# The router logits as 8 rows by 512 tokens, and the rank products behind the third group's value products

## The chip, the cores and the metric

The kernel runs on one core of a Trainium2 chip. Its time is the device time of one execution, in microseconds (us). Several executions are timed, and one more is recorded by the hardware profiler. Engines: PE is TensorE's matmuls, PEld its weight loads, DVE is VectorE, ACT is ScalarE, POOL is GpSimd, SP issues transfers. TensorE's granted clock is given as a share of its full 2.4 GHz: 1.00 is 2.4, 0.50 is 1.2 GHz.

## The reference

The input is 8 images of 16x32 places with 256 channels, 4096 tokens in all. Three parts follow one another: a bilinear attention over rows and columns with a batch norm, a causal attention of 16 heads of 16, and a mixture of 8 experts of which each token takes the best two. The part around the change is the routing:

```python
t = t + attn(ln(t))                                   # 8 batches of 512 tokens
xf = ln(t).reshape(T, 256)
router_probs = sigmoid(xf @ router_w.T)               # T x 8
top_w, sel = top_k(router_probs, 2)
top_w = top_w / (top_w.sum(-1, keepdims=True) + 1e-20)
y = square(relu(xf @ W1[e])) @ W2[e]                  # for each expert e
out = sum over the two chosen experts of y * top_w
return t + out
```

## The kernel before

Three programs run one after the other: the convolution part, the attention part with the routing, and the experts. The change lies in the second (`attention_program`).

There the work is a pipeline over the 8 batches of 512 tokens (128 partitions x 4 tiles of tokens). Step b runs from -2 to 8. In step b the batch b goes through its scores, exponentials and value products ("attends"), the batch f = b - 1 is finished (division, output projection, residual, norm, logits, routing), the values of batch n = b + 1 are made, and tokens, norm, queries and keys of batch m = b + 2 are made. Each step has 40 slots (`NSC`, counted by k). In a slot TensorE computes one unit of scores (L1120) into one of two PSUM banks `sc` and about one matrix of row maxima for the next batch (L1096) into one of three banks `mx`; ScalarE takes the exponential of the unit (L649); VectorE reduces the maxima (L768, L771). All other work of an engine is hung behind a slot by a table `after_unit`, one for each engine; the order inside a slot is that of the code. Every engine runs its own instructions strictly in this order, and semaphores hold it where data or a bank is missing.

What the routing of tile f does in step b, before the change:

- TensorE, k = 33: `route` (L1162) computes the logits as tokens by experts. For each of 4 tiles and 2 halves of the channels, a 128x128 piece of `xfT` is loaded as weights and the 8 columns of the router weights `rwT` stream through, into `pm[0][:, 0:32]`.
- ScalarE, k = 33: the exponential of the negative logits, 128x32, into `rprob` (L715).
- VectorE, k = 34 and 36: `pick_best` (L807) for the best and the second expert: a sigmoid from the exponential, then the largest, a mask, and a tie break. The first call is `pick0`, the second `pick1`; the latter raises `pick_sb`.
- TensorE, k = 37: `rank` (L1170) counts with five small products of ones and `pick` how many tokens ahead chose the same expert. It waits for `pick_sb`.
- TensorE, k = 38: `weigh` for group 2 ("weigh2", L1124): value products of a quarter of the heads, 32 instructions. Groups 0 and 1 stand at k = 11 and 24, group 3 at k = 2 of the next step.
- VectorE, k = 37: the division of group 1 of the heads (`divide1`); k = 38: `place_rows` (L826), which takes the ranks, works out the row of each token in its expert's list, raises `slot_sb`, and raises `tok_col` for the indirect transfers of POOL (`scatter`, L590).

Then the next step starts on TensorE with the values (`values_of`, L1070), the unit k = 0, and `out2`, the transposes of group 2 of the heads into `pm[0]`, which must not overwrite the ranks:

```python
if k == after_unit["out2"] and finishes:
    after(pe, slot_sb, 2 * f)
    ...
    out_tokens(f, 2, pm[0])
```

The banks `pm[0]` and `pm[1]` are used in turn by nearly all of this work. `yT` holds the batch-normed input of batch m from k = 2 to k = 5.

Of the kernel before, what the change touches and what calls it, by code (L numbers as in the profile page):

```python
# [20 lines left out]
ALU = mybir.AluOpType  # L21
ACT = mybir.ActivationFunctionType
AX = mybir.AxisListType

P = 128
B, T, N, D = 8, 16, 32, 256
S = T * N
ST = S // P
DC = D // P
# [3 lines left out]
E, W, TOPK = 8, 256, 2  # L33
# [29 lines left out]
def after(eng, sem, count):  # L63

    if isinstance(count, int) and count <= 0:
        return
    eng.wait_ge(sem, count)
# [261 lines left out]
def attention_program(nc, io, keep):  # L329
# [6 lines left out]
    res, ident = keep["res"], keep["ident"]  # L336
    with ExitStack() as ctx:
# [3 lines left out]
        def sem(name):  # L341
            return ctx.enter_context(nc.semaphore(name))
# [6 lines left out]
        yT = sb("yT", [P, DC, S])  # L349
# [29 lines left out]

        xf = xh  # L380
        xfT = attT

        cum, best, tokid = keep["cum"], keep["best"], keep["tokid"]
        rprob, left, tied = (keep["stats"][:, i * ST * E:(i + 1) * ST * E].rearrange("p (t e) -> p t e", t=ST) for i in range(3))
# [4 lines left out]
        place = sb("place", [P, TOPK, ST, E])  # L389
# [13 lines left out]
        tok_done, xhT_done, qk_done, v_done = (sem(n) for n in ("tok_done", "xhT_done", "qk_done", "v_done"))  # L403
        max_done, sc_done, pv_done = (sem(n) for n in ("max_done", "sc_done", "pv_done"))
        o_done, attT_done, wo_done, xfT_done = (sem(n) for n in ("o_done", "attT_done", "wo_done", "xfT_done"))
        lg_done = sem("lg_done")

        bn_step, yT_sb, tok_sb, ln_step, xh_sb = (sem(n) for n in ("bn_step", "yT_sb", "tok_sb", "ln_step", "xh_sb"))
        xhT_sb, hi_sb, lo_sb, v_sb, max_sb = (sem(n) for n in ("xhT_sb", "hi_sb", "lo_sb", "v_sb", "max_sb"))
# [220 lines left out]
        def _(act):  # L630
# [30 lines left out]
            def step(b, p, finishes, attends, values, makes):  # L661
                f, n, m = b - 1, b + 1, b + 2
                for k in range(NSC):
# [47 lines left out]
                                           ).then_inc(spare_set, 1)  # L711
                    if k == after_unit["logits"] and finishes:
                        act.wait_ge(lg_done, f + 1)
                        after(act, pick_sb, f)
                        act.activation(rprob.rearrange("p t e -> p (t e)"), pm[0][:, 0:ST * E], ACT.Exp, scale=-1.0  # L715
                                       ).then_inc(lg_sb, 1)
                    if k == after_unit["out2"] and attends:
                        out_T(b, 2)

# [5 lines left out]
        def _(dve):  # L725
# [1 line left out]
            after_unit = dict(batch_norm=2, divide2=2, stats0=8, stats1=9, moments=10, divide3=6, norm0=12, norm1=13,  # L727
                              norm_low=20, residual0=15, residual1=16, fstats0=17, fstats1=18,
                              fmoments=19, divide0=22, fnorm0=23, fnorm1=24, queries0=24, queries1=24,
                              keys0=31, keys1=32, pick0=34, pick1=36, divide1=37, place=38)  # L730

            for c in range(DC):
                dve.bn_aggr(cmv[:, c, :], keep["stats"][:].rearrange("p (b c s) -> p c b s", c=DC, s=6)[:, c]).then_inc(bn_step, 1)
# [62 lines left out]
            routed = [0]  # L796

            def then(ins):

                routed[0] += 1  # L800
                ins.then_inc(route, 1)
                dve.wait_ge(route, routed[0])
# [4 lines left out]
            def pick_best(f, k):  # L807
                src = left if k else rprob
                top = best[:, k]
                if k == 0:  # L810
                    dve.wait_ge(lg_sb, f + 1)
                    then(dve.tensor_scalar(rprob, rprob, 1.0, None, ALU.add))
                    then(dve.reciprocal(rprob, rprob))
                    after(dve, rank_done, f)
                then(dve.tensor_reduce(top, src[:], AX.X, ALU.max))
                then(dve.tensor_tensor(tied, src[:], over_e(top), ALU.is_equal))
                then(dve.tensor_tensor(tied, tied, keep["first"][:].unsqueeze(1).broadcast_to([P, ST, E]), ALU.mult))
                then(dve.tensor_reduce(lead[:], tied, AX.X, ALU.max))
                ins = dve.tensor_tensor(pick[:, k], tied, over_e(lead[:]), ALU.is_equal)
                if k == 0:  # L820
                    then(ins)
                    then(dve.scalar_tensor_tensor(left, pick[:, 0], -2.0, rprob, ALU.mult, ALU.add))
                else:
                    ins.then_inc(pick_sb, 1)
# [187 lines left out]
        def _(pe):  # L1012

            after_unit = dict(out2=0, weigh3=2, values0=3, tokens=5, out3=6, weigh0=11, att=10, project0=14,
                              project1=16, norm=18, out0=22, queries0=22, queries1=23, weigh1=24,
                              routed=27, keys0=29, keys1=30, logits=33, out1=35, rank=37, weigh2=38)
            pe.wait_ge(mask_sb, 1 + TOPK)
            pe.wait_ge(route_set, 1)

# [117 lines left out]
            def out_tokens(b, g, bank):  # L1137

                pe.wait_ge(oT_sb, NG * b + g + 1)
                turn(bank, lambda i: oT[:, i * P:(i + 1) * P], ST).then_inc(o_done, 1)  # L1140
# [20 lines left out]

            def route(f):  # L1162
                pe.wait_ge(xfT_sb, DC * (f + 1))
                for i in range(ST):
                    for d in range(DC):
                        mm = pe.matmul(pm[0][:, i * E:(i + 1) * E], xfT[:, d, i * P:(i + 1) * P], keep["rwT"][:, d, :],
                                       start=(d == 0), stop=(d == DC - 1))
                mm.then_inc(lg_done, 1)

            def rank(f):  # L1170

# [10 lines left out]
            def step(b, p, finishes, attends, values, makes):  # L1182
# [3 lines left out]
                for k in range(NSC):  # L1186
# [70 lines left out]
                    if k == after_unit["logits"] and finishes:  # L1257
                        if makes:
                            pe.wait_ge(lo_sb, 2 * DC * m + DC + 1)
                        route(f)  # L1260
                    if k == after_unit["out1"] and attends:
                        if makes:
                            pe.wait_ge(lo_sb, 2 * DC * (m + 1))
                        else:
                            pe.wait_ge(xfT_sb, DC * b)
                        out_tokens(b, 1, pm[1])
                    if k == after_unit["rank"] and finishes:
                        rank(f)
                    if k == after_unit["weigh2"] and attends:
                        weigh(b, p, 2)  # L1270

            run(pe, step)
            pe.wait_ge(cum_sb, B)
# [265 lines left out]
```

## Time and profile before

| | us |
|---|---|
| median of 3 runs | 950.99 |
| lowest, highest | 949.22, 951.19 |
| the profiled execution | 955.04 |
| its span, from first to last instruction | 953.3 |
| TensorE busy | 794.5 |
| VectorE busy | 547.4 |
| ScalarE busy | 348.1 |
| GpSimd busy | 309.5 |
| mean granted clock of TensorE | 0.858 |

Times in the rows further down are those of the profiled execution, counted from the start of its span. The attention part runs from about 112 to 715 us. Matmuls are pipelined and their ends are modelled, so the start of the next instruction tells more than the end of one. A "wait" row says how long an engine stood idle ahead of an instruction, and which instruction's result ended the wait.

### The profile page before, as it was taken

Reading aid. Unit: us, or ns where it says so; the run is one execution under the profiler, and the core shown is the slowest. Engines: PE = TensorE matmul, PEld = TensorE weight load, DVE = VectorE, ACT = ScalarE, POOL = GpSimd, SP = SyncE. Lnnn points to the kernel's source line nnn. Section 1 sums busy time; section 2 is a strip of 40 time slices with the busy share of each in tenths; the row PEclk is TensorE's granted clock in tenths of the full one; section 3 lists DMA queues with packets and bytes.
Section 4 is the critical chain, followed back from the end, with each engine's and each line's share of the span. In section 5 each row is a group of like instructions: output and inputs, shape, how many; then the busy total and the mean of one; then the engine's idle time right before and its main releaser. Section 6 shows DMA issues by size and latency. Waiting matters only on the chain. (4 is left out here: it accounts for less than half of the span.)

```text
span 953.3 us, 15109 instructions
## 1 busy us (share of the span) xinstructions
PE 794.5 (83%) x4705; PEld 550.3 (58%) x4705; DVE 547.4 (57%) x1528; ACT 348.1 (37%) x681; POOL 309.5 (32%) x371
## 2 busy tenths in 40 slices
PE   6999467989998998998989989987840599989994
PEld 5888344555555655665555556544430477767773
DVE  1444526676587686876876866753233255545552
ACT  2223020055454553553545535544410133323331
POOL 5414100021121542434414414444333244424442
PEclk9999775688897997997989979879665699989998
DMA  7310055552704524436145145015016465645551
GB/s 252 95 45 22 0 65 68 73 63 35 100 2 68 113 55 71 78 69 113 46 68 112 35 63 107 24 45 201 23 45 222 135 173 172 169 117 154 155 165 52
DMA packets 53579, 87.54 MB, mean 92 GB/s; under 512 B 9887, under 2 KB 24479, under 8 KB 53248
## 3 DMA queue, kind: packets, MB, share of 16 engines
q1 hardware_dynamic: 44000, 62.45, 31.5%
q0 software_dynamic: 8352, 22.04, 7.7%
q10 hardware_dynamic: 1152, 2.11, 0.7%
q8 instruction: 39, 0.64, 0.3%
q14 instruction: 36, 0.29, 0.1%
HBM read 30.93 MB, written 30.87 MB: 65 GB/s over the span
## 5 line engine op out<-in xcount | busy, mean ns | idle before, releaser
L649 ACT ACTIVATE prob<-sc 128x512 f32<-128x512 f32 x320 | 183.8, 599 | 207.2 <-PE sc L1120 204.4
L768 DVE CUSTOM_DVE_ANT_0 mx<-mx,causal_row 128x512 f32<-128x512 f32 (+1 forms) x256 | 156.0, 636 | 74.7 <-PE mx L1096 73.7
L1096 PE MATMUL mx<-kst,qst 48*128 48x256 f32 (+3 forms) x512 | 170.8, 414 | 15.2 <-DMA kst<-kh 7.1
L587 POOL TENSOR_SCALAR_AFFINE_SELECT prob<-prob 128x512 f32<-128x512 f32 x128 | 79.5, 634 | 319.2 <-ACT prob L649 318.7
L1120 PE MATMUL sc<-qst,kst 50*128 50x128 f32 (+3 forms) x512 | 150.8, 391 | 16.1 <-ACT prob L649 15.8
L1120 PEld LDWEIGHTS sc<-qst,kst 50*128 50x128 f32 x512 | 80.8, 210 | 72.3 <-ACT prob L649 34.8
L1096 PEld LDWEIGHTS mx<-kst,qst 48*128 48x128 f32 x512 | 89.5, 204 | 32.6 <-DVE rmax L768 17.8
L771 DVE TENSOR_REDUCE rmax<-mx 128x2 f32<-128x512 f32 x96 | 65.3, 688 | 56.6 <-PE mx L1100 54.4
L1132 PE MATMUL pv<-prob,val 128*32 128x512 f32 (+3 forms) x1024 | 94.4, 519 | 0.0
L1447 PE MATMUL yp<-w,sqT 128*128 x312 | 87.7, 404 | 6.1 <-DVE sqT L1386 4.2
L1391 DVE TENSOR_TENSOR sq<-hid 128x256 f32<-128x256 f32 x78 | 33.2, 425 | 95.0 <-ACT hid L1377 95.0
L1437 PE MATMUL hp<-w,xgT 128*128 x312 | 83.2, 390 | 0.0
L597 POOL DMA_INDIRECT rows_dram<-xhm,sloti x64 | 63.2, 987 | 31.6 <-issue 17.5
L1447 PEld LDWEIGHTS yp<-w,sqT 128*128 128x128 f32 x312 | 54.1, 192 | 31.6 <-issue 25.7
L1372 ACT ACTIVATE xgT<-xp 128x256 f32<-128x256 f32 x78 | 30.0, 384 | 109.2 <-PE xp L1423 109.2
L1132 PEld LDWEIGHTS pv<-prob,val 128*32 128x32 f32 x1024 | 33.8, 126 | 58.8 <-issue 53.0
L1423 PE MATMUL xp<-ident,xg 128*128 128x128 f32 x156 | 30.9, 281 | 33.4 <-DMA xg<-rows_dram 33.4
L1359 POOL DMA_INDIRECT rows_dram<-y,xg x39 | 37.2, 955 | 65.9 <-DVE y L1404 65.9
L1362 POOL DMA_INDIRECT out_dram<-y,xg x39 | 38.4, 983 | 60.5 <-DVE y L1404 59.3
L1437 PEld LDWEIGHTS hp<-w,xgT 128*128 128x128 f32 x312 | 54.7, 196 | 4.4
L1377 ACT ACTIVATE hid<-hp 128x256 f32<-128x256 f32 x78 | 30.0, 384 | 60.6 <-PE hp L1437 60.6
L1404 DVE SCALAR_TENSOR_TENSOR y<-yp,xg 128x256 f32<-128x256 f32 x78 | 37.8, 484 | 21.6 <-PE yp L1447 14.9
(184 smaller groups left out, 1319.2 us busy)
## 6 DMA issues: line engine op xcount, KB each, us to landing
xg<-rows_dram SPq DMA_DIRECT2D x39, 258.0 KB, 2.8
xg<-rows_dram SPq DMA_DIRECT2D x78, 129.0 KB, 2.2
qst<-qh SPq DMA_DIRECT2D x64, 128.0 KB, 4.3
kst<-kh SPq DMA_DIRECT2D x64, 128.0 KB, 4.6
xs<-xT_dram SPq DMA_DIRECT2D x8, 512.0 KB, 3.8
qst<-ql SPq DMA_DIRECT2D x32, 128.0 KB, 4.9
kst<-kl SPq DMA_DIRECT2D x32, 128.0 KB, 4.9
w<-w_dram SPq DMA_DIRECT2D x2, 2048.0 KB, 10.9
```

The costliest lines, as they stand in the source:

```text
L587: pool.affine_select(out=blk, in_=blk, compare_op=ALU.is_ge, fill=0.0, base=0, pattern=[[0, GH], [1, P]], channel_multiplier=-1).then_inc( ...
L597: pool.indirect_dma_start(keep["halves"], bass.IndirectOffsetOnAxis(ap=sloti[f % 2][:, k, i:i + 1], axis=0), xhm[:, i, k * META:k * META + ...
L649: act.activation(dst, src, ACT.Exp, scale=HD ** -0.5).then_inc(exp_sb, 1)
L768: dve.tensor_tensor_reduce(mx[at % 3][:, 0:w], mx[at % 3][:, 0:w], causal_row[:, S - w:S], 1.0, NEG, ALU.add, ALU.max, rmax[:, i, half, co ...
L771: dve.tensor_reduce(rmax[:, i, half, col:col + m], mx[at % 3][:, 0:m * w].rearrange("p (h w) -> p h w", w=w), AX.X, ALU.max).then_inc(max_ ...
L1096: mm = pe.matmul(bank[:, k * w:(k + 1) * w], stacked(qst[p], v + k, KROWS, i * P, (i + 1) * P), stacked(kst[p], v + k, KROWS, 0, w), start ...
L1120: mm = pe.matmul(bank[:, at:at + S - t * P], stacked(kst[p], v, SROWS, t * P, (t + 1) * P), stacked(qst[p], v, SROWS, t * P, S), start=Tru ...
L1132: mm = pe.matmul(pv[VW * k:VW * (k + 1), t * P:S], val[p][:, t, h * VSTEP:h * VSTEP + VW], prob[:, h % (2 * GH), key_at[t]:key_at[t] + S - ...
L1362: pool.indirect_dma_start(io["out"], bass.IndirectOffsetOnAxis(ap=xg[r][:, D:D + 1].bitcast(U32), axis=0), y[s % YRING][:, META:DW], None, ...
L1404: dve.scalar_tensor_tensor(y[j % YRING][:, META:DW], YP[j % 2][:, 0:D], share, xg[r][:, DW + META:2 * DW], ALU.mult, ALU.add).then_inc(y_s ...
L1437: mm = pe.matmul(HP[j % 2][:, 0:W], xgT[j % 2][:, c, :], w1[:, c, bass.ds(held.get(j) * W, W)], start=(c == 0), stop=(c == DC - 1))
L1447: mm = pe.matmul(YP[j % 2][:, 0:D], sqT[j % 2][:, c, :], w2[:, bass.ds(held.get(j), 1), c, :].rearrange("p e d -> p (e d)"), start=(c == 0 ...
```

## The change

The logits are computed the other way round: the 8 columns of `rwT` are the weights, and 512 tokens stream through, once for each half of the channels, into 8 partitions of `pm[0]`. ScalarE takes the exponential there, 8x512, into 8 rows of `yT`. At k = 35 TensorE turns these into token rows with four transposes (`route_tokens`), back into `pm[0][:, 0:32]`. VectorE reads them from there in the first operation of `pick0`. In VectorE's table `pick0` goes from k = 34 to 36, `pick1` from 36 to 37, `place` from 38 to 39. On TensorE `rank` goes from k = 37 to 38 and there behind `weigh2`. ScalarE's wait for `pick_sb` is dropped.

```diff
+        lgT = yT[0:E, 0, :]
...
                         act.wait_ge(lg_done, f + 1)
-                        after(act, pick_sb, f)
-                        act.activation(rprob.rearrange("p t e -> p (t e)"), pm[0][:, 0:ST * E], ACT.Exp, scale=-1.0
-                                       ).then_inc(lg_sb, 1)
+                        act.activation(lgT, pm[0][0:E, :], ACT.Exp, scale=-1.0).then_inc(lg_sb, 1)
...
-                              keys0=31, keys1=32, pick0=34, pick1=36, divide1=37, place=38)
+                              keys0=31, keys1=32, pick0=36, pick1=37, divide1=37, place=39)
...
-                    dve.wait_ge(lg_sb, f + 1)
-                    then(dve.tensor_scalar(rprob, rprob, 1.0, None, ALU.add))
+                    dve.wait_ge(lgT_done, f + 1)
+                    then(dve.tensor_scalar(rprob, pm[0][:, 0:ST * E].rearrange("p (t e) -> p t e", t=ST), 1.0, None, ALU.add))
...
-                              routed=27, keys0=29, keys1=30, logits=33, out1=35, rank=37, weigh2=38)
+                              routed=27, keys0=29, keys1=30, logits=33, logit_rows=35, out1=35, rank=38, weigh2=38)
...
             def route(f):
                 pe.wait_ge(xfT_sb, DC * (f + 1))
+                for d in range(DC):
+                    mm = pe.matmul(pm[0][0:E, :], keep["rwT"][:, d, :], xfT[:, d, :], start=(d == 0), stop=(d == DC - 1))
+                mm.then_inc(lg_done, 1)
+
+            def route_tokens(f):
+                pe.wait_ge(lg_sb, f + 1)
                 for i in range(ST):
-                    for d in range(DC):
-                        mm = pe.matmul(pm[0][:, i * E:(i + 1) * E], xfT[:, d, i * P:(i + 1) * P], keep["rwT"][:, d, :],
-                                       start=(d == 0), stop=(d == DC - 1))
-                mm.then_inc(lg_done, 1)
+                    mm = pe.transpose(pm[0][:, i * E:(i + 1) * E], lgT[:, i * P:(i + 1) * P], ident[0:E, 0:E])
+                mm.then_inc(lgT_done, 1)
...
+                    if k == after_unit["logit_rows"] and finishes:
+                        route_tokens(f)
                     if k == after_unit["out1"] and attends:
...
+                    if k == after_unit["weigh2"] and attends:
+                        weigh(b, p, 2)
                     if k == after_unit["rank"] and finishes:
                         rank(f)
-                    if k == after_unit["weigh2"] and attends:
-                        weigh(b, p, 2)
```

## Rows read from the trace of the kernel before

**Rows 1.** The page: TensorE's share, and its clock in 40 slices.

```profile
PE 794.5 (83%) x4705; PEld 550.3 (58%) x4705; DVE 547.4 (57%) x1528; ACT 348.1 (37%) x681; POOL 309.5 (32%) x371
...
PEclk9999775688897997997989979879665699989998
```

**Rows 2.** Waits of TensorE: us in total, times, longest us.

```profile
PE pm L1176 <- DVE pick L819: 19.2, 8, 3.4
```

**Rows 3.** Stretches, logits to `out2`: busy us (instructions) by engine, PEclk, DMA share, GB/s.

```profile
295.96:312.95 16.99, 14.46 (x90) 9.68 (x91) 10.92 (x46) 4.73 (x10) 2.83 (x5) 0.60 0.35 56
...
613.44:629.72 16.28, 12.66 (x79) 8.19 (x79) 11.10 (x49) 4.43 (x10) 2.42 (x4) 0.58 0.01 3
```

**Rows 4.** Stretches, `out2` to the next logits: two of five.

```profile
312.95:360.48 47.53, 43.70 (x322) 27.57 (x320) 37.84 (x103) 26.88 (x50) 21.73 (x28) 1.00 0.43 82
...
441.88:490.50 48.62, 44.92 (x321) 28.61 (x319) 38.06 (x103) 26.87 (x50) 21.25 (x28) 0.96 0.43 80
```

**Rows 5.** Finer stretches of the first: logits, units and wait, two value products.

```profile
295.96:298.96 3.00, 3.00 (x18) 2.98 (x18) 1.82 (x5) 0.67 (x2) 0.64 (x1) 0.61 0.13 43
298.96:304.84 5.88, 3.35 (x16) 2.40 (x17) 4.67 (x20) 2.37 (x5) 1.22 (x2) 0.50 0.87 112
...
306.19:310.48 4.29, 4.29 (x33) 1.38 (x33) 2.62 (x16) 0.39 (x1) 0.00 (x0) 0.52 0.00 0
...
314.61:316.90 2.29, 2.29 (x34) 0.94 (x33) 2.25 (x7) 0.65 (x2) 1.68 (x3) 1.00 1.03 168
```

**Rows 6.** Timeline of TensorE, same stretch: start us, us, work, idle before.

```profile
295.96 3.00 PE L1166 MATMUL pm<-rwT,attT 128*128 128x8 f32 x16 [0.24 <-DVE kl L848]
...
304.84 0.23 PE L1176 MATMUL pm<-pick,before 128*128 128x64 bf16 x1 [2.53 <-DVE pick L819]
...
306.19 4.36 PE L1132 MATMUL pv<-prob,val 128*32 128x512 f32 x32
...
312.95 0.66 PE L1023 MATMUL pm<-ident,oT 128*128 128x128 f32 x4
```

**Rows 7.** Timeline of TensorE in the remainder of the same step.

```profile
326.03 0.60 PE L1108 MATMUL mx<-ident,rmax 128*8 128x128 f32 x4 [0.17 <-DVE rmax L768]
...
332.46 1.99 PE L1153 MATMUL pm<-woT,attT 128*128 128x256 f32 x8
334.38 0.44 PE L1120 MATMUL sc<-qst,kst 50*128 50x384 f32 x1
...
335.03 2.00 PE L1153 MATMUL pm<-woT,attT 128*128 128x256 f32 x8
...
337.90 1.06 PE L1023 MATMUL pm<-ident,xhm 128*128 128x128 f32 x8
```

**Rows 8.** Groups of ScalarE: count, busy us, mean ns, idle before, releaser.

```profile
L649 ACT ACTIVATE prob<-sc 128x512 f32<-128x512 f32 x320 | 183.8, 599 | 207.2 <-PE sc L1120 204.4
...
L715 ACT ACTIVATE stats<-pm 128x32 f32<-128x32 f32 x8 | 1.6, 198 | 20.0 <-PE pm L1166 20.0
```

**Rows 9.** Timeline of VectorE behind the first logits.

```profile
300.37 0.17 DVE L812 TENSOR_SCALAR stats<-stats 128x32 f32<-128x32 f32 x1
...
302.31 0.57 DVE L768 CUSTOM_DVE_ANT_0 mx<-mx,causal_row 128x384 f32<-128x384 f32 x1
...
303.31 0.18 DVE L815 TENSOR_REDUCE best<-stats 128x4 f32<-128x32 f32 x1
...
304.70 0.56 DVE L768 CUSTOM_DVE_ANT_0 mx<-mx,causal_row 128x384 f32<-128x384 f32 x1
...
307.01 0.16 DVE L828 SCALAR_TENSOR_TENSOR total<-best 128x4 f32<-128x4 f32 x1
...
308.65 0.16 DVE L840 TENSOR_SCALAR sloti<-slotf 128x4 uint32<-128x4 f32 x1
```

**Rows 10.** Stretches of tiles 6 and 7, from their logits on.

```profile
671.25:685.03 13.78, 11.85 (x72) 7.93 (x72) 5.28 (x27) 4.75 (x10) 2.49 (x5) 0.60 0.00 1
...
705.81:714.67 8.86, 3.96 (x21) 3.77 (x22) 4.36 (x25) 0.20 (x1) 0.00 (x0) 0.50 0.00 1
```

More of the change, by code:

```diff
@@ L405, in attention_program @@
         o_done, attT_done, wo_done, xfT_done = (sem(n) for n in ("o_done", "attT_done", "wo_done", "xfT_done"))
-        lg_done = sem("lg_done")
+        lg_done, lgT_done = sem("lg_done"), sem("lgT_done")
         bn_step, yT_sb, tok_sb, ln_step, xh_sb = (sem(n) for n in ("bn_step", "yT_sb", "tok_sb", "ln_step", "xh_sb"))
```

## The prediction

> **What bounds the kernel now.** I read the page's engine shares and clock line first, then the waits of TensorE, then stretches of the attention stage cut at the logits, and last the timelines of the engines in one step.
>
> TensorE is busy for 83% of the span and no other engine comes near it, but its granted clock is uneven: the slices of the attention stage read 0.5 to 0.9, those before and after it mostly 0.9 [rows 1]. Of its waits inside that stage the rank products are the largest single one: eight waits for `pick`, 19.2 us [rows 2].
>
> Six of the eight tiles (f = 0 to 5) pass through a full step. From the start of their logits to the transposes `out2` of the next step they take 16.3 to 17.0 us at a mean clock of 0.58 to 0.60; the rest of the step, 47.5 us in the first, runs at 1.00 or 0.96 [rows 3, 4]. The reader is to see that the slow clock sits in one place. The remainder that leads up to the next logits stands at full level [rows 4]. Cut finer, the logits are at 0.61 as a mean over the fall, the units and the wait behind them at 0.50, the value products `weigh2` at 0.52, and the next value products are back at 1.00 [rows 5]. So the clock falls from 2.4 to 1.2 GHz while TensorE does the sixteen 8-column logit matmuls (3.00 us), stays there over 2.53 us of idle time for `pick`, and comes back at the end of `weigh2`. That costs twice: `weigh2` takes 4.29 us where the next value products, of the same 32 instructions, take 2.29 [rows 5, 6]. This stretch is therefore bound by TensorE at half clock, with a wait on VectorE inside it. At full clock it would be bound by VectorE's chain, which is the heart of the sum.
>
> **The change, part by part**, in the step of tile f = 0, with 0 at the start of its logits (295.96 us), at full clock.
>
> *Logits.* Two products replace eight. The listing has two instructions per fp32 product, so 16 instructions become four of 512 columns, 2048 columns in all. The output projection streams 2048 columns in 8 instructions: 332.46 to the next score at 334.38, 1.92 us [rows 7]. At half clock they would take twice that, 3.84, against the old 3.00. End: 1.92.
>
> *Exponential.* It turns from 128x32 (0.198 us) to 8x512. The trace has no ScalarE operation on 8 partitions; the bounds are the old form, 0.20, and 128x512, 0.60 [rows 8]. I take 0.60, since the row of equal free length is the nearer one. (The Trainium skill, ScalarE: Activation LUTs, section What ACT_TABLE_LOAD costs, prices by free elements, 186 ns + 0.833 ns each; by it this would be about 0.61.) End: 2.55. The next exponentials queue behind it; ScalarE has idle time here, so they cost nothing; if not, 0.4 us a step. TensorE fills 1.92 to 2.57 with two units of scores and maxima, 0.65 [rows 7], so its new wait for `lg_sb` is about zero; behind that wait stand `out1` and all later units.
>
> *Four transposes back.* Eight 128-column transposes take 1.06 us, 0.13 each; the old 8-column matmuls with a 128-column weight load took 3.00/16, 0.19 each, mostly at half clock [rows 6, 7]. So 0.5 to 0.8; I take 0.55. End: 3.12. `out1` is four transposes more, 0.55, then the unit of k = 36 (0.33): 4.0, and its maxima are in VectorE's hands at about 4.3.
>
> *VectorE.* `pick0` now waits for `lgT_done` at k = 36; the maxima of k = 37 on stand behind it, and TensorE may run three banks ahead of them. The chain has the old durations: one maximum 0.5, `pick0` 1.94 (300.37 to 302.31), one maximum 0.5, `pick1` 1.39 (303.31 to 304.70) [rows 9]. `pick_sb` comes at 4.3 + 4.33 = 8.63. The first operation reading PSUM instead of SBUF I cost at nothing (0.1 at most).
>
> *Rank behind `weigh2`.* TensorE reaches `weigh2` at 4.0 + 1.0 (k = 37 and the double unit of k = 38), and ends it at 5.0 + 2.29 = 7.3. It then waits 1.3 us for `pick_sb` instead of 2.53. The rank products need about 0.3: 8.95. The unit of k = 39, the next step's values and the unit of k = 0 take 2.47 (310.48 to 312.95 [rows 5, 6]): TensorE is ready for `out2` at 11.4.
>
> *Where the stall goes.* `out2` waits for `slot_sb`, the last but one result of `place_rows`. Before, that stood at 308.65 + 0.16, 4.1 us ahead of `out2`. Now: after `pick1` come the division, two maxima and that of k = 39. The old stretch from 304.70 to 307.01 held the same four operations, 2.31. Then `place_rows` 1.80 (307.01 to 308.81) [rows 9]. 8.63 + 2.31 + 1.80 = 12.75. So the 4.1 us of slack are used up, TensorE waits 1.35 us at `out2`, and the stretch ends at 12.75 instead of 16.99: 4.24 us won. Bounds: 5.6 if VectorE were not late (11.4), and 0 or less if the clock falls anyhow (rivals).
>
> POOL's scatter waits for the same rows and so starts about 0.4 us behind `out2`; its first reader in order, the mask for `weigh0`, is eleven units away: nothing, at most 0.4 us a step. No transfer is moved past another.
>
> *Sum.* Five steps of 4.24: 21.2. Tile 5 has no value projection in its stretch and ends on the same VectorE chain: 16.28 - 12.75 = 3.5. Tile 6 (671.25 to POOL's scatter at 685.03, mean 0.60 [rows 10]) enters at half clock: 0 to 2, I take 1. Tile 7 is a bare chain at half clock [rows 10], where each addition is paid in full: exponential 0.4, four transposes about 0.85, logits 3.84 instead of 3.58: -1.5. Against this an allowance: two of the five remainders show 0.96, and one of them is 1.1 us longer [rows 4]; with 1.3 us idle at the rank and 1.35 at `out2` such falls may come in other places. I allow 0.5 us for each of six steps, -3. In all 21.2 + 3.5 + 1 - 1.5 - 3 = 21.2.
>
> The profiled execution took 955.04 (span 953.3), 4.05 above the median of 950.99. The sum gives 933.8 on its own basis, and 929.8 on that of the runs: 930.
>
> **The rivals.**
>
> *A. The clock falls all the same* (0.18). The four streams use 8 of 128 weight columns, and after them come thin units and transposes. For it: the fall came in the logits of every full step. Against it: the transposes of the maxima also have 8 weight columns and stream 128, they stand inside a remainder at 1.00 [rows 4, 7], and where the clock fell the old logits streamed 8 columns each. The price: half clock from the logits to the end of `weigh2`: logits 3.5, exponential 4.1, transposes 5.0, `out1` 6.1, unit 6.7, VectorE from 6.8: 11.1 at `pick_sb`, `weigh2` from 8.0 to 12.4, rank 12.8, k = 39 at 13.3, `place_rows` done at about 15.8. That wins 1.2 us in five steps and 0.5 in the sixth, less 1.5 at the end: 5 us, 946 (943 to 950). The Trainium skill (TensorE: Matmul & The Clock Gate, Part 4: PE-mode transpose) says that transposes don't count as busy work in the way matmuls do; by it the stretch with the turning and `out1` would let the clock fall and this rival would come out. The trace does not bear it out: the remainder that holds the two groups of transposes shown, and others, stays at 1.00.
>
> *B. The wait moves and grows* (0.12). The clock holds, but VectorE is held up 2 us more in picks or maxima, so that `out2` starts near 14.7: 2.2 us a step won, about 11 us in all with the same end and allowance halved: 940 (936 to 943). For it: VectorE is the bound of the new stretch, with 8.4 us of chain in it. Against it: all its operations are shown.
>
> *C. Slower* (0.08). The clock falls, and stays at half level beyond `weigh2`, because TensorE now idles there for `pick` and then for `slot_sb`. Then the value projection (1.6 of the 2.47 us) doubles too: 13.3 + 3.2 + 0.6 = 17.1 at `out2`, and the value products behind it take 2 us more. From the point where the value projection still runs at 0.50 the change loses 0.1 to 2 us a step and 1.5 at the end: 953 to 964, say 956. Against it: `weigh2` brought the clock back in the step shown [rows 5], and the means of 0.58 to 0.60 over equal stretches [rows 3] say the same of the others.
>
> **How the numbers follow.** The forecast as summed has 0.62, 930 (922 to 937). The low end is the sum with the allowance gone, `pick1` without its one slow operation, and tile 6 at 2. To leave out no more than 2 in 10 the range takes in B and the lower half of A: 922 to 946. A measurement of this kernel can tell about 0.2%, 1.9 us. Faster: 0.62 + 0.12 + 0.14 of A = 0.88. Within: 0.04 of A and 0.01 of C. Slower: 0.07.
>
> **What would show it.** Right: the new logits as four 512-column instructions of about 0.48 us each at 1.00; 1.00 through `weigh2`, then 2.3 us long; the wait for `pick` near 1.3 us and behind `weigh2`; a new wait of about 1.3 us at `out2` for `slot_sb`; logits to `out2` 12 to 13.5 us. Wrong: a clock of 0.50 between the logits and `weigh2` (A), VectorE's chain from the turned logits to `slot_sb` well over 8.4 us (B), the value projection at half clock (C).

## The result, and the profile after

| | before | after |
|---|---|---|
| median of 4 runs, us | 950.84 | 935.07 |
| lowest, highest | 949.22, 951.19 | 932.81, 941.70 |
| the profiled execution, and its span | 955.04, 953.3 | 933.02, 931.3 |

The ratio is 0.9854, with a 95% interval of 0.9816 to 0.9891: the kernel became faster by 1.5%. From one profiled execution to the other it is 22.0 us. Ratios here and below are taken over executions in the fast state; one counts as slow when it lies over 1.5% above the fastest of its kernel.

The page of the changed kernel, clock line:

```profile
PEclk9999875777999999999999999878955799989998
```

Against [rows 1] it reads 9 in all fifteen slices from the eleventh on, where it read 7, 8 and 9 in turn; the page gives 776.4 us busy for TensorE, 18.1 less. The waits of TensorE that the change is about:

```profile
PE pm L1022 <- DVE sloti L839: 8.9, 7, 2.3
PE pm L1179 <- DVE pick L818: 8.7, 6, 3.1
```

The wait for `pick` fell from 19.2 us [rows 2] to 8.7, and a wait of `out2` for `slot_sb` took its place with 8.9. The stretches of the changed kernel (us, busy time and instructions of PE, PEld, DVE, ACT, POOL, then clock, DMA share, GB/s): first logits to `out2`, the remainder behind it, then tile 5; and the first stretch cut finer into logits, units with the turning and `out1`, `weigh2`, and the rest:

```profile
295.22:307.84 12.62, 9.98 (x82) 5.54 (x82) 10.99 (x46) 5.58 (x11) 2.49 (x4) 1.00 0.56 92
307.84:356.86 49.02, 45.21 (x319) 28.50 (x319) 38.07 (x106) 26.27 (x49) 22.20 (x28) 0.97 0.39 76
597.11:611.25 14.14, 10.06 (x71) 4.50 (x71) 10.65 (x47) 5.17 (x10) 2.49 (x4) 0.88 0.01 3
295.22:297.11 1.89, 1.89 (x6) 0.35 (x6) 1.82 (x5) 0.67 (x2) 0.64 (x1) 1.00 0.00 1
297.11:300.51 3.40, 2.92 (x24) 2.09 (x24) 2.43 (x9) 2.70 (x6) 0.11 (x1) 1.00 0.79 139
300.51:302.87 2.36, 2.36 (x33) 0.94 (x32) 2.15 (x9) 0.53 (x1) 1.11 (x2) 1.00 1.04 118
302.87:307.84 4.97, 2.81 (x23) 2.17 (x22) 4.58 (x27) 1.69 (x3) 0.64 (x1) 1.00 0.38 82
```

The first stretch went from 16.99 us at 0.60 [rows 3] to 12.62 at 1.00, and none of its four parts is at half clock any more. The price stands in the second row: the remainder, 47.53 at 1.00 before [rows 4], is 49.02 at 0.97. The timeline of TensorE in the same stretch:

```profile
295.22 1.88 PE L1164 MATMUL pm<-attT,rwT 128*8 128x512 f32 x4 [0.24 <-DVE kl L847]
...
297.79 0.41 PE L1170 MATMUL pm<-ident,yT 8*128 8x8 f32 x4
...
303.99 0.20 PE L1179 MATMUL pm<-pick,before 128*128 128x64 bf16 x1 [1.12 <-DVE pick L818]
...
307.84 0.66 PE L1022 MATMUL pm<-ident,oT 128*128 128x128 f32 x4 [1.04 <-DVE sloti L839]
```

Against [rows 6]: the logits take 1.88 for 3.00, `weigh2` 2.36 for 4.36, the wait for `pick` is 1.12 for 2.53, and `out2` has a wait of 1.04 that it did not have.

**Where the 22.0 us came from.** The other four full steps took 13.05, 12.61, 12.62 and 12.61 from logits to `out2`. The five together won 21.30 (84.81 before, 63.51 after). Tile 5 won 2.14, tile 6 1.86 and the remainder of step 7 0.81; the time ahead of the first logits is 0.74 shorter, and that from tile 7's logits to the end 0.86 (tile 7 itself lost 1.04, and what follows it, mostly the experts, became 1.90 shorter). The five remainders before step 7 gave back 5.71: four became 1.2 to 1.5 us longer, and the one that stood at 0.96 before [rows 4] 0.3.

### The profile page after: what moved, and what is told of

Read it like the earlier page. It is cut to its first block and busy times, and to the rows that moved or that the text cites. A ratio compares the mean times of both kernels' runs of the same rounds, so it can differ in the third digit from the quotient of the medians.

```text
span 931.3 us, 14974 instructions
## 1 busy us (share of the span) xinstructions
PE 776.4 (83%) x4641; PEld 523.0 (56%) x4641; DVE 549.2 (59%) x1528; ACT 350.3 (38%) x681; POOL 310.1 (33%) x371
## 5 line engine op out<-in xcount | busy, mean ns | idle before, releaser
L1095 PE MATMUL mx<-kst,qst 48*128 48x256 f32 (+3 forms) x512 | 163.7, 398 | 15.1 <-DMA kst<-kh 7.1
L1119 PE MATMUL sc<-qst,kst 50*128 50x128 f32 (+3 forms) x512 | 144.3, 374 | 19.4 <-ACT prob L650 19.1
L1119 PEld LDWEIGHTS sc<-qst,kst 50*128 50x128 f32 x512 | 75.2, 194 | 83.7 <-issue 40.3
L1095 PEld LDWEIGHTS mx<-kst,qst 48*128 48x128 f32 x512 | 86.0, 198 | 32.5 <-DVE rmax L767 17.9
L1131 PE MATMUL pv<-prob,val 128*32 128x512 f32 (+3 forms) x1024 | 86.3, 483 | 0.0
L1409 DVE SCALAR_TENSOR_TENSOR y<-yp,xg 128x256 f32<-128x256 f32 x78 | 37.8, 484 | 20.9 <-PE yp L1452 11.3
## 6 DMA issues: line engine op xcount, KB each, us to landing
w<-w_dram SPq DMA_DIRECT2D x2, 2048.0 KB, 11.3
```

The lines of the kernel that those rows point to most:

```text
L1095: mm = pe.matmul(bank[:, k * w:(k + 1) * w], stacked(qst[p], v + k, KROWS, i * P, (i + 1) * P), stacked(kst[p], v + k, KROWS, 0, w), start ...
L1119: mm = pe.matmul(bank[:, at:at + S - t * P], stacked(kst[p], v, SROWS, t * P, (t + 1) * P), stacked(qst[p], v, SROWS, t * P, S), start=Tru ...
L1131: mm = pe.matmul(pv[VW * k:VW * (k + 1), t * P:S], val[p][:, t, h * VSTEP:h * VSTEP + VW], prob[:, h % (2 * GH), key_at[t]:key_at[t] + S - ...
```

## The experiments

The change has two halves: it makes the logits broad (512 columns for 8, with a new layout and its turning), and it moves the rank products behind `weigh2`, with the picks one slot later. The prediction held the 8-column logits responsible for the fall of the clock (the theory of the streams). Its opponent is the theory of the wait: that TensorE, idle for `pick`, loses the clock, and that only the order counts. The first four runs shared one chip and 19 runs of the kernel before (median 947.93).

**The changed kernel again.** No edit. It was measured on two more chips.

> The changed kernel once more, unedited, as the reference beside the others and a second profile of it. Both theories: 933 to 942, logits to out2 about 12.6 us in tiles 0 to 4, and, if the place of the remaining clock falls is what varies, falls of 3.4 us somewhere in the remainders.

> The changed kernel again, unedited, as the mark for the three others on this chip. Ratio to the kernel before 0.980 to 0.990, as in the two measurements there are (0.9854 and 0.9837); logits to out2 12.6 us in at least four of the five full steps.

Measured: 931.80 (928.57 to 938.82), ratio 0.9837 [0.9791, 0.9883]; and 930.88 (924.25 to 940.19), ratio 0.9842 [0.9797, 0.9888]. The result repeats. Executions of this one kernel lie up to 16 us apart, and a profile of a long one shows where: logits to `out2` is 12.62 as before, while its first remainder reads

```profile
307.55:359.92 52.37, 48.57 (x319) 29.16 (x319) 37.73 (x106) 26.49 (x49) 22.25 (x28) 0.90 0.37 71
```

for 49.02. The same instructions (319 of TensorE) take longer because the clock falls in more places.

**Broad logits, rank products in their old place.** The changed kernel with one slot of TensorE's table altered; the picks stay where the change put them. In the diffs from here on, lines are shortened and lines between them left out.

```diff
-  logits=33, logit_rows=35, out1=35, rank=38, weigh2=38)
+  logits=33, logit_rows=35, out1=35, rank=37, weigh2=38)
```

> The changed kernel with the rank products back ahead of the third group's value products (k = 37). Theory S (the clock fell because the old logits streamed 8 columns at a time; the swap alone cures it): clock 1.00 in the logits; TensorE idles about 4 us for pick ahead of the rank instead of 1.1, no wait at out2, logits to out2 about 14.6, so 2 us a step lost against the change: about 947; if the 4 us of idle time bring a fall of their own, the value products double to 4.3 and it is 955. Theory W (the idle time for pick made the clock fall; the move of the rank cures it): the clock falls to 0.50 from the wait on as before, logits to out2 near 17, time near 951.

Measured: 961.73 (959.46 to 965.21), ratio 1.0177 [1.0129, 1.0225], slower than before, and slower than the 955 expected for a fall in the idle time. Its stretches, logits, logits to rank products, the idle time for `pick` inside that, and `weigh2`, and the wait of the rank products:

```profile
293.33:295.21 1.88, 1.88 (x6) 0.34 (x6) 1.82 (x5) 0.67 (x2) 0.64 (x1) 1.00 0.00 1
295.21:302.10 6.89, 2.32 (x22) 1.69 (x21) 5.57 (x22) 2.63 (x5) 1.22 (x2) 0.92 0.79 114
297.54:302.10 4.56, 0.00 (x2) 0.01 (x1) 4.15 (x18) 0.90 (x2) 1.22 (x2) 0.88 0.88 99
303.45:307.94 4.49, 4.49 (x35) 1.46 (x34) 0.96 (x4) 0.39 (x1) 0.00 (x0) 0.52 0.00 0
```
```profile
302.10 0.23 PE L1179 MATMUL pm<-pick,before 128*128 128x64 bf16 x1 [4.56 <-DVE pick L818]
```

The logits hold 1.00, as the theory of the streams says. But TensorE then idles 4.56 us, the clock falls in that idle time (a mean of 0.88), and `weigh2` runs at half clock again (4.49 us, 0.52); 17.48 us to `out2`. A wait can bring the fall by itself. (The later picks make this wait longer than the 2.53 of before, so this run also pays for them.)

**Old logits, rank products moved.** The kernel before with the order of the change: rank products behind `weigh2`, picks and `place` at the later slots.

```diff
-  pick0=34, pick1=36, divide1=37, place=38)
+  pick0=36, pick1=37, divide1=37, place=39)
...
-  logits=33, out1=35, rank=37, weigh2=38)
+  logits=33, out1=35, rank=38, weigh2=38)
...
-                    if k == after_unit["rank"] and finishes:
-                        rank(f)
                     if k == after_unit["weigh2"] and attends:
                         weigh(b, p, 2)
+                    if k == after_unit["rank"] and finishes:
+                        rank(f)
```

> The kernel before with the rank products behind the third group's value products and the picks and place at the slots of the change, but the old logits (8 columns streamed, 16 instructions). Theory S: the clock still falls to 0.50 in the logits of each full step and comes back with the value products; logits to out2 about 15.8, mean clock near 0.65; 944 to 948. Theory W: with the wait out of the way the clock holds at 1.00 or nearly so; logits to out2 about 12.6; 933 to 940.

Measured: 941.37 (936.48 to 948.17, 10 runs), ratio 0.9943 [0.9909, 0.9978]: below the 944 to 948 of the theory of the streams, and above the 933 to 940 of the theory of the wait. Logits, logits to `weigh2`, and `weigh2`, in the first step; then the logits of the second step and what lies between them and `weigh2` there:

```profile
296.12:298.51 2.39, 2.39 (x18) 2.37 (x18) 1.82 (x5) 0.67 (x2) 0.64 (x1) 0.78 0.00 1
298.51:303.17 4.66, 4.40 (x22) 3.12 (x21) 2.83 (x10) 2.58 (x6) 0.54 (x1) 0.50 0.98 147
303.17:307.66 4.49, 4.49 (x35) 1.45 (x35) 4.15 (x17) 0.38 (x1) 0.68 (x2) 0.50 0.21 24
358.32:360.21 1.89, 1.89 (x17) 1.87 (x17) 1.82 (x5) 0.68 (x2) 0.64 (x1) 1.00 0.01 2
360.21:363.70 3.49, 3.20 (x21) 2.25 (x20) 2.83 (x10) 2.58 (x6) 0.54 (x1) 0.80 0.80 139
```

In the first step TensorE is busy for 4.40 of the 4.66 us behind the logits and waits for no `pick`, and still the clock falls within the logits and stays down. So a fall comes with the narrow streams and without that wait. It does not always come inside them: in two of the five steps, the second and the fourth, the same sixteen narrow matmuls held 1.00, and the clock fell behind them, 4.0 us after their start, ahead of `weigh2`. The full steps took 13.31 to 14.71 us from logits to `out2`.

**Only the stream made broad.** The kernel before, with the 8 router columns repeated 16 times along the stream: the same 16 instructions, operands and order, 128 columns each. The exponential then reads the first 8 of each 128.

```diff
-  act.activation(rprob.rearrange("p t e -> p (t e)"), pm[0][:, 0:ST * E], ACT.Exp, scale=-1.0
+  act.activation(rprob, pm[0][:].rearrange("p (t c) -> p t c", t=ST)[:, :, 0:E], ACT.Exp, scale=-1.0
...
-  mm = pe.matmul(pm[0][:, i * E:(i + 1) * E], xfT[:, d, i * P:(i + 1) * P], keep["rwT"][:, d, :],
+  mm = pe.matmul(pm[0][:, i * P:(i + 1) * P], xfT[:, d, i * P:(i + 1) * P],
+                 keep["rwT"][:, d, :].unsqueeze(1).broadcast_to([P, P // E, E]),
```

> The kernel before with one thing changed: each logit product streams the 8 router columns sixteen times over, 128 columns, into a bank of four tiles by 128 columns, of which the exponential reads the first 8 of each tile. Order, weight loads, picks, waits are the old ones. Theory S: the clock stays at 1.00 through the logits, which take 2.0 us instead of 3.0; the idle time for pick grows to about 3.5 us; logits to out2 13.5 if the clock holds over that wait (about 931), 15.6 if it falls there (about 943). Theory W: nothing changes, falls at the same place, 950.

Measured: 938.14 (937.48 to 941.39, 10 runs), ratio 0.9924 [0.9897, 0.9951], between the 931 and the 943 that the theory of the streams had given. Logits; logits to the last unit ahead of `weigh2`; `weigh2` with that unit; and the wait of the rank products:

```profile
290.54:292.60 2.06, 2.06 (x18) 1.94 (x18) 1.82 (x5) 0.68 (x2) 0.64 (x1) 1.00 0.00 1
292.60:298.25 5.65, 2.56 (x24) 1.89 (x24) 4.74 (x22) 2.37 (x5) 1.24 (x2) 1.00 0.93 135
298.25:302.60 4.35, 4.35 (x38) 1.54 (x36) 3.26 (x19) 0.60 (x1) 0.00 (x0) 0.61 0.07 8
```
```profile
297.79 0.20 PE L1177 MATMUL pm<-pick,before 128*128 128x64 bf16 x1 [3.08 <-DVE pick L819]
```

Sixteen times the columns take 2.06 us for 3.00 [rows 5], because the clock stays at 1.00; the narrow form at 1.00, in the run above, takes 1.89, so the breadth itself costs 0.17. This is the cleanest test of the cause: on TensorE nothing but the stream's width differs, and the fall in the logits is gone in all five full steps. It then comes with the wait for `pick` (3.08 us here) and holds in `weigh2`: in three steps it begins as that wait ends or just behind it, in the other two inside it.

So both theories hold half. Narrow logits bring a fall, and so does the wait; each cure alone leaves the other fall in place and gains 0.6 or 0.8%, or loses, as the run with the later picks and the rank products in their old place. Only both together keep 1.00 from the logits to `out2`, in most steps; they gain 1.6% on this chip, about the sum of the two.

**Broad streams and moved rank products, without the layout.** The edits of the last two runs together, on the kernel before: no 8 x 512 form, no turning.

> The kernel before with 128-column streams in its logits and the rank products behind weigh2, but without the 8 x 512 layout, without the turning and with the 128x32 exponential: the fourth corner of the square (old or broad streams, rank ahead of or behind weigh2). Theory 'breadth and order': all the change does lies in broad streams and the place of the rank products, so this gains as much as the change: 1.00 from the logits to out2, 12.3 to 13 us for it, and a time within 5 us of the changed kernel. Rival 'layout': the shape of 8 rows itself, with its turning, is needed; then the logits or weigh2 show 0.50 here and the stretch takes 14 us or more, 938 or above.

Measured: 938.18, but its six runs lie between 920.46 and 944.68, so this time decides nothing; the 5 us expected were missed by the median (930.88 for the changed kernel on this chip). The profiled run (926.75) shows the first stretch and its remainder:

```profile
293.52:305.89 12.37, 9.92 (x90) 6.92 (x91) 10.98 (x46) 5.33 (x11) 2.50 (x4) 1.00 0.58 94
305.89:354.77 48.88, 45.04 (x320) 28.66 (x320) 38.10 (x106) 26.28 (x49) 22.20 (x28) 0.97 0.39 76
```

12.37 at 1.00, against 12.62, and 12.37 or 12.38 in the other four full steps: for the stretch the breadth is what counts, not the layout. What the whole kernel gains without the layout is taken up below, in other orders.

**The picks one slot earlier.** The changed kernel with

```diff
-  pick0=36, pick1=37, divide1=37, place=39)
+  pick0=35, pick1=36, divide1=37, place=38)
```

> The changed kernel with pick0, pick1 and place_rows one unit earlier on VectorE (35, 36, 38 for 36, 37, 39); TensorE's order is the same. Theory 'VectorE sets the stretch': one maximum, about 0.5 us, less stands ahead of each, so rank and out2 wait some 0.5 to 1.0 us less (now 1.12 and 1.04 in the first step), logits to out2 falls from 12.6 to 11.6 to 12.1, and five steps give 2.5 to 5 us: a ratio to the changed kernel of about 0.996. Rival 'maxima late instead': VectorE waits at pick0 for the turned logits and the maxima behind it come late, so TensorE waits there for what it no longer waits for later: stretch 12.6, no difference. Second rival 'clock': shorter idle changes where the falls land, remainders 47.5 or 52 for 49, and hides the gain either way.

Measured: 924.96 (922.95 to 927.01), ratio 0.9798 [0.9760, 0.9837], and in a second measurement on another chip, where it was the mark for two others,

> The changed kernel with its picks one unit earlier, unedited, as the mark for the two others on this chip: ratio to the kernel before 0.976 to 0.984, one fall of 3.4 us in weigh2 of most steps, remainders 47.5 us.

928.36 (925.05 to 934.34), ratio 0.9843 [0.9791, 0.9895], with the fall in `weigh2` of three of the five steps. On the first chip it is 5.9 us below the changed kernel's 930.88. The first stretch, its remainder, the units ahead of `weigh2`, `weigh2`, and the stretch of the fifth step; and the wait for a free bank of the maxima, in the first and the fifth:

```profile
293.55:307.07 13.52, 11.66 (x82) 6.10 (x83) 10.87 (x46) 4.99 (x10) 2.69 (x5) 0.87 0.44 71
307.07:354.60 47.53, 43.72 (x321) 27.54 (x319) 37.83 (x103) 26.87 (x50) 22.00 (x28) 1.00 0.44 82
298.51:300.49 1.98, 0.59 (x5) 0.20 (x3) 1.81 (x8) 0.75 (x2) 1.22 (x2) 1.00 1.13 127
300.49:304.35 3.86, 3.86 (x35) 1.44 (x35) 3.19 (x15) 0.00 (x0) 0.00 (x0) 0.59 0.27 31
538.68:550.63 11.95, 10.09 (x83) 5.61 (x83) 10.73 (x45) 4.99 (x10) 2.49 (x4) 1.00 0.50 80
```
```profile
300.12 0.44 PE L1095 MATMUL mx<-kst,qst 48*128 48x384 f32 x1 [1.39 <-DVE rmax L767]
...
545.25 0.44 PE L1095 MATMUL mx<-kst,qst 48*128 48x384 f32 x1 [1.39 <-DVE rmax L767]
```

Three things at once. In the step where the clock held, the stretch is 11.95, 0.67 less: VectorE's chain did set its length. In the other four TensorE waits 1.39 or 1.40 us ahead of `weigh2` for maxima that stand behind the picks, and `weigh2` falls to half clock. The fifth step has the same wait and no fall, so the wait does not bring it every time. And in turn the first remainder runs at 1.00 and 47.53, as two more of the next three do: there the fall has moved from the remainder into the stretch, and both together take 61.05 instead of 61.64.

**Group 0 of the value products moved into the slots where the remainder falls.** In the changed kernel that fall begins here (TensorE, project of the next queries):

```profile
337.92 0.50 PE L1052 MATMUL pm<-xhT,qkv_hi 128*128 128x512 f32 x1
...
339.04 0.63 PE L1052 MATMUL pm<-xhT,qkv_hi 128*128 128x512 f32 x1
```

behind slots with transposes and short waits for ScalarE and VectorE. `weigh0`, which is broad work, was put there.

```diff
-  out3=6, weigh0=11, att=10, project0=14,
+  out3=6, weigh0=19, att=10, project0=14,
...
-  out3=2, values=4, tokens=5, out0=15, att=10, norm=19,
+  out3=2, values=4, tokens=5, out0=21, att=10, norm=19,
```

> The changed kernel with the first group's value products (weigh0, 32 broad instructions, 2.3 us) moved from unit 11 to unit 19 on TensorE, and their reading on ScalarE from 15 to 21. It asks whether the fall of 3.4 us that each remainder of the changed kernel has at units 19 to 22 is brought by the thin work of that place (transposes of the norm, waits for ScalarE). Theory 'thin place': with broad products there the clock holds, the remainders go from 49.0 to 47.5, five to six of them give 6 to 8 us, ratio to the changed kernel about 0.992. Rival 'it moves': the place that weigh0 leaves (units 11 to 15) gets the fall, or the old place keeps it; remainders 48.5 to 50, no difference or, with ScalarE's later reading in the way of out0, up to 5 us slower.

Measured: 946.86 (942.84 to 948.85, 12 runs), ratio 1.0006 [0.9975, 1.0036]: the whole gain of the change is gone. It is 16.0 us above the changed kernel on this chip, where the rival allowed 5. The first remainder, and a piece of it that holds the output projection, which follows where `weigh0` had stood:

```profile
313.34:366.12 52.78, 48.67 (x320) 30.93 (x320) 38.32 (x106) 26.27 (x49) 22.16 (x28) 0.90 0.36 70
331.12:341.36 10.24, 10.16 (x26) 6.94 (x26) 6.13 (x22) 1.70 (x4) 1.88 (x3) 0.50 0.02 4
```

The stretch ahead of it is untouched at 12.63. The place that lost the broad work fell to 0.50, and each half of the projection took 3.78 us where it takes 1.99 at full clock [rows 7]; in the next three remainders at least one half is slow too. `weigh0` in its new place ran at full clock, 2.36 us, in four of five remainders. The rival that the fall moves was right, and in the first two remainders it grew on the way; a third long fall, 10.2 us at 0.50, lies ahead of the first logits, which start at 300.71 instead of 295.22. So in most steps broad work in a thin place held the clock, and taking it from another place lost it there. The remainders alone do not show that the edit is slower, as the long execution of the unedited kernel above has one of 52.37 (there the projection ran at full clock, and `weigh0`, in its old place, took 4.04 us); the time of twelve runs does.

**Group 2 of the value products into the gap.** With the picks early, as two runs above, `weigh2` goes ahead of the wait for maxima.

```diff
-  rank=38, weigh2=38)
+  rank=38, weigh2=36)
```

> The changed kernel with its picks one unit earlier and weigh2 at unit 36 instead of 38, so that its 32 broad products fill the gap of 1.39 us in which TensorE waits for maxima behind the picks. Theory 'a gap ahead of broad work lets the clock fall': the fall of 3.4 us inside weigh2 (3.86 us for 2.36) goes, logits to out2 comes down from 13.5 to 11.3 to 12.0 us, remainders stay at 47.5 to 49; five steps give 3 to 9 us, 916 to 922 us. Rival 'one fall a step stays': the fall comes back in the remainder (49) or at the rank products, which then wait for the second pick; the time is within 3 us of the mark. Second rival: rank waits over 1 us for the pick, out2 no earlier, and VectorE, with maxima held up behind weigh2, gives a stretch of 12.6: slower by up to 5 us.

Measured: 919.89 (915.42 to 923.40), ratio 0.9751 [0.9705, 0.9798]; 8.5 us below the mark on the same chip. First stretch and remainder:

```profile
293.48:304.42 10.94, 10.13 (x83) 5.67 (x83) 9.72 (x44) 5.50 (x11) 2.46 (x4) 1.00 0.62 105
304.42:351.94 47.52, 43.71 (x320) 27.54 (x320) 38.40 (x108) 26.36 (x50) 22.20 (x28) 1.00 0.41 78
```

`weigh2` takes 2.36 us in every step, and all six stretches, that of tile 5 with them, 10.94 to 10.96. The first two remainders are at 47.52, the next two at 49.01 and 48.50. The theory of the gap held, and the stretch came out below the 11.3 us that it gave as the least. The first rival had the fall come back once in every step; it came back in the later remainders only.

**The same two orders with broad streams and no layout.** First with the picks early only, then with `weigh2` at 36 as well.

> 128-column streams with the rank products behind weigh2, no turning, and the picks one unit earlier as in the mark. Theory 'breadth and order', as before: the 8 x 512 layout itself brings nothing beyond broad streams, so this is within 3 us of the mark (exponential 0.4 us shorter, no turning of 0.4 us, logits 0.17 us longer), with 1.00 from the logits on. Rival 'layout': slower than the mark by 5 us or more, with 0.50 in the logits.

> 128-column streams without the 8 x 512 layout and its turning, picks one unit earlier, rank products at 38, weigh2 at 36. It repeats the comparison of breadth and layout in the order that left no gap ahead of weigh2 (logits to out2 10.95 us, ratio to the kernel before 0.975 with the layout). Theory 'breadth and order': without the gap the layout makes no difference, 10.5 to 11.3 us for the stretch with 1.00 throughout, ratio 0.970 to 0.981. Rival 'layout': a fall in the logits or in weigh2 in every step, stretch 13 us or more, ratio 0.985 or above.

With the picks early only: 932.16 (929.78 to 935.02), ratio 0.9870 [0.9822, 0.9919], 3.8 us above the mark and so outside the 3 us expected. Its logits hold 1.00, but the gap ahead of `weigh2` is longer than with the layout, and `weigh2` falls in every step:

```profile
300.74 0.43 PE L1096 MATMUL mx<-kst,qst 48*128 48x384 f32 x1 [1.98 <-DVE rmax L768]
```

With `weigh2` at 36 too: 914.70 (911.46 to 918.03), ratio 0.9655 [0.9617, 0.9694], below the range that was expected and the fastest of all. First stretch, and a remainder:

```profile
294.07:305.14 11.07, 9.87 (x90) 7.00 (x90) 9.67 (x44) 5.22 (x11) 2.49 (x4) 1.00 0.63 105
...
427.01:474.54 47.53, 43.69 (x319) 27.54 (x319) 38.52 (x108) 26.36 (x50) 21.82 (x28) 1.00 0.43 78
```

All six stretches take 11.07. The remainder shown is one of the two without a fall; the five take 50.71, 49.02, 47.53, 47.54 and 42.93. The layout is not needed: with 16 times repeated columns and this order the kernel is 3.4% faster than before, as against 1.5 to 1.6% with the change. Why it also stands below the version with the layout (0.9751, on another chip) was not tried; their profiled runs lie only 1.2 us apart (914.25 and 915.42).

## Why the prediction was right, and where it missed

The time forecast, 930, stands 5.1 us from the median of 935.07, and 1 to 2 us from the two later ones. That the later ones are so near is partly luck, as on those chips the kernel before was faster too: the gain in the medians was 15.8, 16.1 and 14.5 us where 21 was forecast. The case that it took as likeliest is the one that came, and its main term was well sized; three other terms (the allowance, tile 5, tile 6) and one judgement missed.

**The stretch.** Predicted 12.75 and five times 4.24, together 21.2; measured 12.61 to 13.05, together 21.30. Step by step in the first stretch: logits 1.88 (1.92 predicted); exponential on 8 partitions

```profile
297.14 0.59 ACT L715 ACTIVATE yT<-pm 8x512 f32<-8x512 f32 x1 [1.25 <-PE pm L1164]
```

It took 0.59 (0.60 predicted, from the row of equal free length). By the Trainium skill (ScalarE: Activation LUTs, section What ACT_TABLE_LOAD costs), which prices by free elements, the estimate was 0.61, and the trace agrees. The four transposes took 0.41, or 0.34 to the next work (0.55 predicted). VectorE's chain:

```profile
299.28 0.56 DVE L767 CUSTOM_DVE_ANT_0 mx<-mx,causal_row 128x384 f32<-128x384 f32 x1 [0.40 <-PE mx L1095]
...
299.77 0.18 DVE L811 TENSOR_SCALAR stats<-pm 128x32 f32<-128x32 f32 x1
...
300.59 0.49 DVE L815 TENSOR_TENSOR stats<-stats,best 128x32 f32<-128x32 f32 x1
301.12 0.55 DVE L816 TENSOR_TENSOR stats<-stats,first 128x32 f32<-128x32 f32 x1
...
303.74 0.19 DVE L818 TENSOR_TENSOR pick<-stats,lead 128x32 bf16<-128x32 f32 x1
...
307.62 0.16 DVE L839 TENSOR_SCALAR sloti<-slotf 128x4 uint32<-128x4 f32 x1
```

It starts, with the maximum ahead of `pick0`, 4.06 us after the logits began (4.3 predicted), and `pick0` itself at 4.55 (4.8). `pick0` took 2.6 (1.94) and the second pick about 1.0 (1.39): with the earlier start these misses nearly cancel, which is luck. The four operations behind the second pick took 2.13 (2.31), `place_rows` 1.80 as predicted, and `slot_sb` came at 12.56 (12.75). Both waits came where they were put: 1.12 for `pick` behind `weigh2` (1.3) and 1.04 at `out2` (1.35).

**The allowance.** "I allow 0.5 us for each of six steps, -3": the remainders gave back 5.71. The mechanism was named (falls in other places), the size was not seen. Every one of the five remainders now holds a fall; the rows of the projection of the queries, above, show one.

**Tile 5.** 3.5 us predicted, 2.14 won: this stretch was taken to end on VectorE's chain at full clock, but the clock falls within its logits, and the stretch stands at 0.88 and 14.14 us.

```profile
597.11 3.00 PE L1164 MATMUL pm<-attT,rwT 128*8 128x512 f32 x4
```

So broad logits do not hold the clock everywhere: the same four instructions take 1.88 us in the first step. The second measurement of the changed kernel has this stretch at 0.88 and 14.10. Why the clock falls there was not tried.

**Tiles 6 and 7.** From the logits to POOL's scatter, and the bare chain of tile 7:

```profile
651.97:663.89 11.92, 10.02 (x70) 4.47 (x73) 6.36 (x28) 5.14 (x10) 2.49 (x4) 0.86 0.00 0
684.67:694.57 9.90, 4.55 (x13) 1.14 (x14) 4.36 (x25) 0.59 (x1) 0.00 (x0) 0.50 0.00 1
```

Tile 6 won 1.86 (1 predicted, 2 as its bound); tile 7 lost 1.04 [rows 10] (1.5 predicted).

**The sum.** 21.2 was forecast, and the profiled executions differ by 22.0, but the five terms of the forecast came out at 21.30 + 2.14 + 1.86 - 1.04 - 5.71 = 18.55. The other 3.45 came from places that it had put at nothing: ahead of the first logits (0.74), the remainder of step 7 (0.81) and behind tile 7 (1.90). That the sums meet so closely is luck.

**The rivals.** A, that the clock falls all the same, did not come in four of the five full steps: the first stretch is at 1.00 from the logits through `weigh2`, its piece with the turning and `out1` (297.11 to 300.51) too. By the rule of the Trainium skill (TensorE: Matmul & The Clock Gate, Part 4: PE-mode transpose) that transposes do not count as busy in the way matmuls do, that piece would have let it fall, as the prediction read the rule. The trace does not bear this out, but it is no test of transposes alone, as most of the 2.92 busy us of that piece are scores and maxima. In the second step, of 13.05 us, the clock fell once, only inside `weigh2` (4.05 us), and in tile 5 it fell in the logits, as A had it. B would have put `out2` near 14.7: it came at 12.6. C asked for the value projection at 0.50: the row from 302.87 to 307.84, which holds it, is at 1.00.

**The judgement that was incomplete.** The prediction put the fall on the narrow logits alone and priced the move of the rank products only as a shorter wait (1.3 for 2.53). The runs showed that the wait brings a fall of its own: broad logits with the rank products in their old place keep the slow `weigh2`, with the old picks (3.08 us of wait, 0.8% faster than before) as with the later ones (4.56 us, 1.8% slower). The stretch came out because the change does both. What C feared, idle time that costs the clock, is real, but it showed in the old order, ahead of `weigh2`, and not behind it, where the changed kernel has its two waits of 1.12 and 1.04 us.

**The median.** The forecast carried a sum from the profiled execution over to the median. The medians differ by 15.8 on the first chip, and not by 22.0: the profiled execution of before lay 4.2 above its median, that of the changed kernel 2.1 below. The changed kernel's executions spread from 924 to 942 us, and the long execution of 938.82 shown above differs from the first profiled one mainly in its remainders, not in its stretches.

## What to carry to other kernels

Where a stretch shows TensorE busy and yet at half clock, look at the width of what streams: work that loads many weights for a few columns can cost the clock for all that stands behind it, and streaming more columns, even useless repeats, can be the faster form. After a cure, look where the clock falls next: here one cause hid a second, and the two cures alone were worth 0.6 and 0.8%, both together 1.6%. Where broad work is at hand, put it into the gap ahead of a wait, and look at what the place that it leaves does next.

## What the runs showed of the hardware that was not expected

- A busy TensorE can lose its clock. With the rank products moved, the old logits of the first step are busy 2.39 of 2.39 us while the clock falls (0.78 as a mean); the same 16 instructions with 128 columns, in the run that widens only the stream, are busy 2.06 of 2.06 and hold 1.00.
- A fall that is prevented at one place can come at another with the same work: remainders of the same 319 or 320 instructions took 47.5, 49.0 or 52.4 us.
- Small VectorE operations on 128x32 took 0.49 and 0.55 us instead of 0.19 while POOL ran its masks (in the changed kernel from 300.40 on, below; VectorE's rows are above). In the kernel before, the one slow operation of the second pick (0.55 us, from 303.78 on) fell into the time of the same masks too (303.07 to 304.29). That POOL is the cause was not tried.

```profile
300.40 1.22 POOL L588 TENSOR_SCALAR_AFFINE_SELECT prob<-prob 128x512 f32<-128x512 f32 x2 [3.80 <-ACT prob L650]
```
